# Placing tokens beside the second shared expert, gathering the first routed rows there, and block barriers without GpSimd's DMA drain

## The chip, the cores and the metric

One core of a Trainium2 chip runs the whole program in one launch. The metric is the device time of that launch in microseconds. "TensorE" (PE) multiplies, "VectorE" (DVE) and "ScalarE" (ACT) work elementwise, "GpSimd" (POOL) here mostly issues DMAs with indices, and "SyncE" (SP) issues plain DMAs.

## What is computed

Four sequences of 1024 tokens with 256 features pass two layers, each an attention and a feed-forward stage with experts. The change lies in the first feed-forward stage:

```python
logits = flat @ gate_w                                   # 4096 tokens, 16 experts
scores = softmax(logits) + gate_b
_, topi = top_k(scores, 2)                               # two experts per token
weights = take_along_axis(logits, topi)
capacity = ceil(4096 * 2 / 16 * 1.25)                    # 640 tokens per expert
def per_expert(gid, w1, w3, w2):
    wm = where(assigned to gid, its weight, -inf)
    vals, idx = top_k(wm, capacity)                      # the best 640 of them
    return idx, (silu(flat[idx] @ w1) * (flat[idx] @ w3) @ w2) * vals
out = zeros.at[idxs].add(ys)
shared = mean over 2 of  silu(flat @ sw1) * (flat @ sw3) @ sw2   # for every token
```

So every token passes two shared experts, and at most 640 tokens pass each of 16 routed experts. Which tokens an expert takes is settled by a threshold per expert (its 640th best logit) and, for equal logits, by the token's number.

## The kernel before

The program is a row of blocks (`nc.Block()`), each with one instruction stream per engine; at a block's end stands a barrier of all five engines, and each engine drains before it. In this barrier GpSimd also empties its DMA queue. Order inside a block is kept by semaphores: `then_inc` counts up, `wait_ge` waits.

The first layer's feed-forward goes so. `normalise` makes normalised rows, their transpose in two halves (`xh`, `xl`, a high part and the rest), and the logits; the rows also go to HBM (`xn_rows`). `route0` picks each token's two experts. `shared_expert(e=0)` runs over 8 blocks of 512 tokens, in each over 4 chunks of the hidden width: 32 units. For a unit TensorE makes two hidden products (`hidden`, 12 matmuls into `hb`), ScalarE the silu, VectorE the gating product and the low half `gl`, and TensorE multiplies back (`back`, 12 matmuls into `yb`). TensorE's order is `hidden` of the next unit, then `back` of the last one. When four units are through, VectorE adds `yb` to `x_sb` (`add`, at chunk 2 of the next block), and `back` at chunk 0 waits for that by `y_added`. Beside the first shared expert the threshold search runs, one bit per unit, so VectorE has more to do there and TensorE now and then waits for it.

Then comes placement, in two blocks of their own. `take` compares the keys with the threshold, counts what lies above, and gives each chosen token its rank within its expert: counts go to TensorE, which sums them over partitions by matmuls with `ones` and `before` (a triangle), and VectorE scans over the 32 token tiles (`prefix`). It does so twice, for equal logits and for all chosen. `slots0` adds the expert's base and picks, for each of a token's two choices, whether it was kept, its weight and its slot. Tensors there are 128 x 512 (16 experts x 32 tiles), float32.

`shared_expert(e=1)` follows with nothing beside it on VectorE. GpSimd meanwhile writes the slot table: it zeroes `table` in HBM, scatters the token numbers with 64 indirect DMAs, and reads the table back as `ids`.

`routed_experts` runs 16 experts of 5 tiles of 128 rows. GpSimd gathers the rows of an expert from `xn_rows` by `ids` into `xr` (`ex_rows`, two experts' worth, 5 indirect DMAs each); SyncE loads weights, ScalarE and VectorE split them and the transposed rows into two halves; TensorE turns the rows (`turn`), then `hidden` and `back`. ScalarE copies results, GpSimd stores them in `y_rows`, and at its end waits for the stores. The next stage, `combine_to_queries`, gathers from `y_rows` with 64 indirect DMAs. At the end of the program `sorted_experts` scatters the output and waits for it.

## Time and profile before

| | |
|---|---|
| median of 3 runs | 2782.74 us (2782.66 to 2790.05) |
| the profiled run | 2781.93 us |
| its span | 2780.1 us |
| TensorE matmuls busy | 2264.5 us (81%) |
| VectorE busy | 1894.0 us (68%) |
| ScalarE busy | 1222.5 us (44%) |
| GpSimd busy | 370.5 us (13%) |
| mean granted TensorE clock | 0.917 of full speed |

The busy shares are means over stages with different limits. The stretch that the change touches lies between 1204 us, where the first shared expert begins, and 1966 us, where the stage behind the routed experts begins; the end of the program is touched too. Register, branch and semaphore instructions are not counted as busy, so a barrier shows as idle time; a sequencer's DRAIN at a barrier has a row of its own in the view of the block's line.

### The profile page before, as it was taken

The numbers are of one execution on the slowest core, as the hardware profiler recorded it, in microseconds if no ns is written. First come the engines' busy times: TensorE is split into PE (matmuls) and PEld (weight loads), VectorE is DVE, ScalarE is ACT, GpSimd is POOL, SyncE is SP. The second block draws the span as 40 slices with busy tenths as digits, with TensorE's granted clock in tenths as the row PEclk, the third lists the DMA queues.
The fourth block names the chain that finished last, engine by engine and source line by source line (L and its number), as shares of the span: only waits on it lengthen the run. The fifth ranks groups of instructions, "written<-read, shape, count | busy, mean of one in ns | idle before, by whom it ended". The sixth has DMA issues, their size and how long they took to land. (4 is left out here: it accounts for less than half of the span.)

```text
span 2780.1 us, 39117 instructions
## 1 busy us (share of the span) xinstructions
PE 2264.5 (81%) x13112; PEld 1637.2 (59%) x13113; DVE 1894.0 (68%) x3490; ACT 1222.5 (44%) x2912; POOL 370.5 (13%) x390
## 2 busy tenths in 40 slices
PE   4899999999999998468859699999556777741697
PEld 3555555555555555357748599999333444431576
DVE  6888888888788877675553355555566888788333
ACT  3544544455444443221112255555456777731132
POOL 0000000000000000020037222221542011000243
PEclk8999999999999999778879899999777999975799
DMA  3666666666666667200000434442683212042231
GB/s 100 145 148 154 149 149 144 153 148 151 144 141 149 154 151 168 86 31 0 0 1 1 91 121 131 132 125 76 124 189 72 44 26 46 1 159 83 63 94 57
DMA packets 133251, 284.94 MB, mean 102 GB/s; under 512 B 28776, under 2 KB 67675, under 8 KB 133100
## 3 DMA queue, kind: packets, MB, share of 16 engines
q1 hardware_dynamic: 114903, 238.21, 35.9%
q0 software_dynamic: 16464, 44.18, 6.7%
q8 instruction: 83, 1.36, 0.2%
q10 hardware_dynamic: 1733, 0.64, 0.1%
q14 instruction: 68, 0.56, 0.1%
HBM read 87.90 MB, written 37.09 MB: 45 GB/s over the span
## 5 line engine op out<-in xcount | busy, mean ns | idle before, releaser
L457 ACT ACTIVATE probs<-tile,neg_max 128x1178 f32<-128x1178 f32 x256 | 318.8, 1246 | 473.2 <-DVE neg_max L546 473.2
L546 DVE TENSOR_REDUCE neg_max<-tile 128x1 f32<-128x1178 f32 x256 | 351.5, 1373 | 159.1 <-PE tile L293 158.9
L333 PE MATMUL out_acc<-probsT,v_pair 128*64 128x256 f32 (+1 forms) x2560 | 383.1, 399 | 28.8 <-DMA probsT<-probs_blocks 28.7
L555 DVE STREAM_TRANSPOSE probs_blocks<-probs 128x1152 f32<-128x1152 f32 x256 | 341.9, 1336 | 0.0
L292 PE MATMUL tile<-k_high_low,q_high_twice 128*128 128x512 f32 (+1 forms) x768 | 289.9, 378 | 7.4 <-ACT probs L457 7.4
L293 PE MATMUL tile<-k_high_low,q_low 128*128 128x512 f32 (+1 forms) x768 | 251.3, 357 | 0.0
L333 PEld LDWEIGHTS out_acc<-probsT,v_pair 128*64 128x64 f32 (+1 forms) x2560 | 141.8, 135 | 163.5 <-issue 84.9
L292 PEld LDWEIGHTS tile<-k_high_low,q_high_twice 128*128 128x128 f32 x768 | 145.2, 189 | 118.9 <-issue 89.9
L2084 ACT ACTIVATE c_exps<-c_s,c_neg_max 128x154 f32<-128x154 f32 x512 | 192.8, 405 | 31.5 <-DVE c_neg_max L2131 29.3
L1271 ACT ACTIVATE sh_gated<-sh_h 128x512 f32<-128x512 f32 x64 | 38.3, 599 | 283.9 <-PE sh_h L1172 283.9
L1532 DVE TENSOR_TENSOR ex_gated<-ex_gated,ex_h 128x256 f32<-128x256 f32 (+1 forms) x128 | 62.3, 487 | 146.4 <-ACT ex_gated L1489 146.4
L1170 PE MATMUL ex_h<-ex_x_hi,ex_w_hi 128*128 128x384 f32 (+1 forms) x512 | 159.5, 312 | 1.0 <-DVE ex_x_lo L1519 1.0
L293 PEld LDWEIGHTS tile<-k_high_low,q_low 128*128 128x128 f32 x768 | 146.6, 191 | 23.3
L1171 PE MATMUL ex_h<-ex_x_lo,ex_w_hi 128*128 128x384 f32 (+1 forms) x512 | 159.4, 311 | 0.0
L1172 PE MATMUL ex_h<-ex_x_hi,ex_w_lo 128*128 128x384 f32 (+1 forms) x512 | 159.2, 311 | 0.0
L1051 POOL MEMSET ones<- 128x128 f32 x1 | 0.2, 204 | 1127.5 <-POOLq L205 1127.5
L1170 PE MATMUL sh_h<-xT_hi,sh_w_hi 128*128 (+1 forms) x256 | 106.1, 414 | 46.6 <-PEq L1089 29.3
L2210 PE MATMUL c_s<-keys_stack,q_stack 97*128 97x308 f32 (+1 forms) x256 | 72.5, 367 | 70.4 <-ACT c_exps L2084 48.8
L1489 ACT ACTIVATE ex_gated<-ex_h 128x256 f32<-128x256 f32 (+1 forms) x128 | 56.1, 438 | 167.6 <-PE ex_h L1172 167.6
L2131 DVE TENSOR_REDUCE c_neg_max<-c_s 128x4 f32<-128x616 f32 x128 | 100.9, 793 | 28.7 <-PE c_s L2210 28.7
L2210 PEld LDWEIGHTS c_s<-keys_stack,q_stack 97*128 97x128 f32 x256 | 40.4, 197 | 128.6 <-ACT c_exps L2084 95.3
L2084 ACT ACTIVATION_READ_ACCUMULATOR c_exps<-c_s,c_neg_max 128x1 f32 x512 | 113.3, 221 | 0.0
(442 smaller groups left out, 5488.6 us busy)
## 6 DMA issues: line engine op xcount, KB each, us to landing
probsT<-probs_blocks SPq DMA_DIRECT2D x768, 144.0 KB, 3.7
probsT<-probs_blocks SPq DMA_DIRECT2D x256, 160.0 KB, 3.0
ex_stage<-in_L_ffn_ew SPq DMA_DIRECT2D x48, 512.0 KB, 3.8
y_rows<-ex_y POOLq DMA_DIRECT2D x16, 640.0 KB, 3.2
q_stack<-q_hi SPq DMA_DIRECT2D x16, 512.0 KB, 8.7
w_stage<-in_L_ffn_W SPq DMA_DIRECT2D x16, 512.0 KB, 3.9
x_sb<-in_x SPq DMA_DIRECT2D x4, 1024.0 KB, 13.8
xn_rows<-ln_rows SPq DMA_DIRECT2D x8, 512.0 KB, 2.9
```

The source lines that it names most:

```text
L292: pe.matmul(dst[:, a:a + n], qh[:, (t // 2) % 2, h, q], k1[:, par, h, a:a + n], start=True, stop=False)
L293: ins = pe.matmul(dst[:, a:a + n], ql[:, (t // 2) % 2, h, q], k1[:, par, h, a:a + n], start=False, stop=True)
L333: ins = pe.matmul(outp[h * DH:(h + 1) * DH, 0:256], v[0:rows(c), (t // 4) % 2, c, h * DH:(h + 1) * DH], pT[0:rows(c), t % 2, :, c, 2 * h:2 ...
L457: act.activation(probs[:, n % PROBS, 0:KEYS], tile[(5 * t + j) % 2][:, 0:KEYS], ACT.Exp, bias=neg_max[:, t % 2, j:j + 1], accum_out=sums[: ...
L546: dve.tensor_reduce(neg_max[:, t % 2, j:j + 1], tile[(5 * t + j) % 2][:, 0:KEYS], AX.X, ALU.max, negate=True).then_inc(maxed, 1)
L555: dve.transpose(pb[:, t % 2, :, 0:KC - 1, j, :].rearrange("p b c r -> p c b r"), probs[:, n % PROBS, 0:(KC - 1) * P].rearrange("p (c b r) ...
L1170: pe.matmul(out, w_hi, x_hi, start=first, stop=False)
L1171: pe.matmul(out, w_hi, x_lo, start=False, stop=False)
L1172: return pe.matmul(out, w_lo, x_hi, start=False, stop=last)
L2084: ins = act.activation(exps_sb[:, n, h, :], st[n % 2][:, h // 2, (h % 2) * S:(h % 2 + 1) * S], ACT.Exp, bias=neg[:, par, col], accum_out=s ...
L2131: dve.tensor_reduce(neg[:, par, n * 4:n * 4 + 4], st[n % 2][:, :, 0:2 * S].rearrange("p q (h s) -> p q h s", h=2), AX.X, ALU.max, negate=T ...
L2210: ins = pe.matmul(st[n % 2][:, q, 0:2 * S], qs[:, par, pair, n * P:(n + 1) * P], k, start=True, stop=True)
```

## The change

Every block is opened with `nc.Block(no_gpsimd_drain=True)`: its closing barrier has no drain of GpSimd. Where a block's last GpSimd work was covered by that drain alone, a wait is added. The blocks `take` and `slots0` are gone; a class `Placement` holds their instructions as two generators, one for VectorE and one for TensorE, which the second shared expert steps once per unit for 16 units; for that its first four blocks of tokens are written out instead of looped. `yb` shrinks from four PSUM banks to two, with two tiles in one bank, and placement's matmuls get the two that come free. GpSimd's scatters run by choice (32 for the first, 32 for the second), each half behind a semaphore of placement, and when the table is read back GpSimd gathers the rows of the first two routed experts in the same block, into `ex_rows`, which is now made early and whose room also stages the shared weights. `routed_experts` no longer gathers experts 0 and 1.

```diff
-        with nc.Block() as block:
+        with nc.Block(no_gpsimd_drain=True) as block:
...
+class Placement:
+    UNITS = 16
...
+    def vector(self, dve, banks):
...
+        def tile_prefix(n):
+            dve.wait_ge(self.totalled, n)
+            step.then(dve.tensor_copy(a[:, :, :], tiles[:, :].rearrange("p (e t) -> p e t", t=TT)))
+            step.then(dve.tensor_tensor_scan(flat(rank[:, :, :]), self.cst["keep"][:, :], flat(a[:, :, :]), 0.0, ALU.mult, ALU.add))
...
+        step.then(dve.tensor_tensor(rank[:, :, :], rank[:, :, :], th.hit[:, :, :], ALU.mult))
+        dve.tensor_tensor(chosen[:, :, :], chosen[:, :, :], rank[:, :, :], ALU.add).then_inc(self.counted, 1)
+        yield
+        dve.wait_ge(self.counted, 3)
+        tile_prefix(3)
+        yield
+        slot_prefix()
+        step.then(dve.tensor_tensor(rank[:, :, :], rank[:, :, :], th.spread(self.base[:, :]), ALU.add))
+        yield
+        for j, pick in enumerate((self.first, self.second)):
+            step.then(dve.tensor_tensor(self.t1[:, :, :], pick[:, :, :], te(chosen), ALU.mult))
+            step.then(dve.tensor_reduce(self.kept[:, j, :], self.t1[:, :, :], AX.X, ALU.add))
+            yield
+            step.then(dve.tensor_tensor(self.t1[:, :, :], self.t1[:, :, :], te(rank), ALU.mult))
+            step.then(dve.tensor_reduce(self.slot[:, j, :], self.t1[:, :, :], AX.X, ALU.add))
...
+            dve.tensor_copy(r["scatter"][:, j, :], self.kept[:, j, :]).then_inc(self.ready, 1)
+            yield
+        for j, pick in enumerate((self.first, self.second)):
+            step.then(dve.tensor_tensor(self.t1[:, :, :], pick[:, :, :], te(chosen), ALU.mult))
+            yield
+            step.then(dve.tensor_tensor(self.t1[:, :, :], self.t1[:, :, :], self.logits[:, :, :], ALU.mult))
+            step.then(dve.tensor_reduce(r["weight"][:, j, :], self.t1[:, :, :], AX.X, ALU.add))
+            yield
...
+    def tensor(self, pe, banks):
...
+        for n, counts in ((2, self.rank), (3, self.chosen)):
+            if n == 3:
+                yield
+                yield
+            pe.wait_ge(self.counted, n)
+            pe.matmul(within[:, :], before[:, :], flat(counts), start=True, stop=True)
+            pe.matmul(tiles[:, :], ones[:, :], flat(counts), start=True, stop=True).then_inc(self.totalled, 1)
+            yield
...
+        pool.wait_ge(self.lo_done, 6)
...
-                    for t in range(TT):
-                        for j in range(2):
+                    for j in range(2):
+                        pool.wait_ge(placement.ready, j + 1)
+                        for t in range(TT):
...
+                    for e_ in range(2):
+                        for j in range(NT0):
+                            pool.indirect_dma_start(out=xr[:, e_, j, :], out_offset=None, in_=xn_rows,
...
+            written = 1 if placement is None else Placement.UNITS // HC
...
+                        if placement is not None and isinstance(u, int):
+                            next(placing, None)
...
-                gather(0)
-                gather(1)
-                pool.wait_ge(turned, 3)
-                gather(2)
```

How VectorE's order changes in the second shared expert, at a unit behind which the additions stand. Before, in the loop over the blocks of tokens (`sh_gated` is the gating product, `sh_g_lo` the low half, `x_sb` the addition):

```order
L1298 REGISTER_ALU
L1299 TENSOR_TENSOR sh_gated<-sh_gated,sh_h 128x512 [waits sh1_silu]
L1284 TENSOR_TENSOR sh_g_lo<-sh_gated,sh_g_hi 128x512 [waits sh1_g_hi_done]
L1290 ISA [waits sh1_y_made]
L1290 SCALAR_TENSOR_TENSOR x_sb<-sh_y,x_sb 128x256
```

Now, at unit 5, at the end of the second block's second chunk (`pl_prefix_sum` is the copy of `tiles`, the row after it the scan):

```order
L1377 TENSOR_TENSOR sh_gated<-sh_gated,sh_h 128x512 [waits sh1_silu]
L1362 TENSOR_TENSOR sh_g_lo<-sh_gated,sh_g_hi 128x512 [waits sh1_g_hi_done]
L1165 COPY pl_prefix_sum<-sh_beside 128x512 [waits pl_totalled,pl_counted]
L1166 SCALAR_TENSOR_TENSOR slot_rank<-keep,pl_prefix_sum 128x512 [waits pl_step]
L1368 SCALAR_TENSOR_TENSOR x_sb<-sh_y,x_sb 128x256 [waits sh1_y_made,pl_step]
L1368 SCALAR_TENSOR_TENSOR x_sb<-sh_y,x_sb 128x256 x3
```

Copy and scan, with their wait for TensorE's totals, have moved between the low half and the additions.

TensorE's order at the second pair of prefix matmuls. Before, in `take`'s block and at the start of the second shared expert (`chosen` and `slot_rank` are the counts):

```order
L1030 MATMUL total<-count_part,ones 128x16 [waits take_counted]
L1031 MATMUL within<-slot_rank,before 128x512
L1032 MATMUL tile_totals<-slot_rank,ones 128x512
L1034 MATMUL within<-chosen,before 128x512 [waits take_counted]
L1035 MATMUL tile_totals<-chosen,ones 128x512
L999 UNCONDITIONAL_BRANCH
L1317 UNCONDITIONAL_BRANCH [waits barrier_Pool_Activation_PE_DVE_SP_release]
L1170 MATMUL sh_h<-xT_hi,sh_w_hi 128x512
```

Now, in the second shared expert at unit 5 (`sh_beside` are the two banks):

```order
L1237 MATMUL sh_h<-xT_hi,sh_w_hi 128x512
L1238 MATMUL sh_h<-xT_lo,sh_w_hi 128x512
L1239 MATMUL sh_h<-xT_hi,sh_w_lo 128x512
L1229 MATMUL sh_beside<-chosen,before 128x512 [waits pl_counted]
L1230 MATMUL sh_beside<-chosen,ones 128x512
L1423 MATMUL sh_y<-sh_w_hi,sh_g_hi 128x256 [waits sh1_y_added,sh1_g_lo_done,sh1_g_hi_done]
L1424 MATMUL sh_y<-sh_w_lo,sh_g_hi 128x256
```

The pair has moved from a block of its own to between `hidden` of unit 6 and `back` of unit 4, which waits for the addition (`sh1_y_added`).

GpSimd's order from the slot table on. Before:

```order
L1248 DMA slot_token<-zero_ids 128x80
L1252 DMA slot_token<-token,slot_or_beyond 10240x1 [waits software_dma0_0]
L1252 DMA slot_token<-token,slot_or_beyond 10240x1 x63
L1256 DMA slot_ids<-slot_token 128x16x5 [waits software_dma0_1]
L1244 UNCONDITIONAL_BRANCH [waits software_dma0_2]
L1425 UNCONDITIONAL_BRANCH [waits barrier_Pool_Activation_PE_DVE_SP_gather]
L1435 ISA x2
L1429 DMA ex_rows<-xn_rows,slot_ids 128x256 x10
L1429 DMA ex_rows<-xn_rows,slot_ids 128x256 [waits ex_turned]
L1429 DMA ex_rows<-xn_rows,slot_ids 128x256 x4
```

Now:

```order
L1317 DMA slot_token<-zero_ids 128x80
L1322 DMA slot_token<-token,slot_or_beyond 10240x1 [waits pl_slots_ready,software_dma0_0]
L1322 DMA slot_token<-token,slot_or_beyond 10240x1 x31
L1322 DMA slot_token<-token,slot_or_beyond 10240x1 [waits pl_slots_ready]
L1322 DMA slot_token<-token,slot_or_beyond 10240x1 x31
L1326 DMA slot_ids<-slot_token 128x16x5 [waits software_dma0_1]
L1330 DMA ex_rows<-xn_rows,slot_ids 128x256 [waits software_dma0_2]
L1330 DMA ex_rows<-xn_rows,slot_ids 128x256 x9
L1313 UNCONDITIONAL_BRANCH
L1512 UNCONDITIONAL_BRANCH [waits barrier_Pool_Activation_PE_DVE_SP_gather]
L1516 DMA ex_rows<-xn_rows,slot_ids 128x256 [waits ex_turned]
L1516 DMA ex_rows<-xn_rows,slot_ids 128x256 x4
```

Ten gathers have moved ahead of the barrier, and the scatters wait for the slots in two halves.

## Rows read from the trace of the kernel before

**Rows 1.** Windows of three stretches: PE, PEld, DVE, ACT, POOL busy; PEclk, DMA, GB/s.

```profile
1395.00:1430.00 35.00, 7.73 (x11) 2.90 (x11) 24.62 (x51) 0.00 (x0) 0.00 (x0) 0.61 0.00 0
1433.60:1566.30 132.70, 132.03 (x761) 116.47 (x759) 50.66 (x92) 35.88 (x64) 69.18 (x65) 1.00 0.02 1
1356.40:1361.80 5.40, 5.34 (x19) 4.79 (x20) 1.11 (x2) 0.00 (x0) 0.00 (x0) 0.50 0.00 0
```

**Rows 2.** Timeline at the seams around placement: start, us, engine, line, [idle <-releaser].

```profile
1393.87 1.42 DVE L1290 SCALAR_TENSOR_TENSOR x_sb<-sh_y,x_sb 128x256 f32<-128x256 f32 x4 [2.39 <-PE sh_y L1342]
...
1429.18 0.20 DVE L1164 CAST slot_or_beyond<-kept 128x64 int32<-128x64 f32 x1
...
1429.91 0.76 PE L1170 MATMUL sh_h<-xT_hi,sh_w_hi 128*128 128x512 f32 x1 [16.94 <-PEq L1144]
```

**Rows 3.** Groups by line from 1395 to 1430 us: busy us, mean ns | idle.

```profile
L1016 DVE TENSOR_TENSOR_SCAN slot_rank<-keep,prefix_sum 128x512 f32<-128x512 f32 x2 | 2.4, 1224 | 0.1
...
L1158 DVE TENSOR_TENSOR pick_value<-pick_chosen,slot_rank 128x512 f32<-128x512 f32 x2 | 2.1, 1029 | 0.1
...
L1035 PE MATMUL tile_totals<-chosen,ones 128*128 128x512 f32 x2 | 1.9, 1061 | 0.0
```

**Rows 4.** Timeline of the second shared expert: unit 8's activation, the last additions.

```profile
1465.26 0.60 ACT L1271 ACTIVATE sh_gated<-sh_h 128x512 f32<-128x512 f32 x1 [3.14 <-PE sh_h L1172]
...
1566.53 1.42 DVE L1290 SCALAR_TENSOR_TENSOR x_sb<-sh_y,x_sb 128x256 f32<-128x256 f32 x4 [2.50 <-PE sh_y L1342]
```

**Rows 5.** Timeline of the first shared expert: TensorE behind an addition.

```profile
1356.46 0.55 PE L1340 MATMUL sh_y<-sh_w_hi,sh_g_hi 128*128 128x256 f32 x1 [3.65 <-DVE x_sb L1290]
```

**Rows 6.** Timeline of GpSimd's slot table, and its sequencer's branch (line's own view).

```profile
1433.21 1.05 POOL L1252 DMA_INDIRECT slot_token<-token,slot_or_beyond  x1 [2.09 <-DMA slot_token<-zero_ids]
...
1519.78 0.98 POOL L1252 DMA_INDIRECT slot_token<-token,slot_or_beyond  x1 [0.30 <-issue]
...
1523.00 1.22 POOL L1256 DMA_DIRECT2D slot_ids<-slot_token  x1 [2.25 <-DMA slot_token<-token,slot_or_beyond]
...
L1244 POOLq COMPARE_BRANCH  x1: 38/38/38, 1527.4 to 1527.4; - x1
```

**Rows 7.** Timeline of one scatter beside VectorE.

```profile
1449.77 0.69 DVE L1284 TENSOR_TENSOR sh_g_lo<-sh_gated,sh_g_hi 128x512 fp32r<-128x512 f32 x1
1450.01 1.30 POOL L1252 DMA_INDIRECT slot_token<-token,slot_or_beyond  x1 [0.30 <-issue]
```

**Rows 8.** Timeline of the routed experts' start.

```profile
1568.22 1.40 SPq L1417 DMA_DIRECT2D ex_stage<-in_L_ffn_ew  x3
...
1576.87 1.23 DVE L1515 TENSOR_TENSOR ex_w_lo<-ex_stage,ex_w_hi 128x1024 fp32r<-128x1024 f32 x1 [0.80 <-ACT ex_w_hi L1461]
...
1581.73 0.95 POOL L1429 DMA_INDIRECT ex_rows<-xn_rows,slot_ids  x1 [0.30 <-issue]
...
1585.43 1.11 PE L1564 MATMUL ex_tb<-ident,ex_rows 128*128 128x128 f32 x4 [18.95 <-DMA ex_rows<-xn_rows,slot_ids]
...
1587.22 0.69 DVE L1519 TENSOR_TENSOR ex_x_lo<-ex_tb,ex_x_hi 128x512 fp32r<-128x512 f32 x1 [9.12 <-ACT ex_x_hi L1465]
...
1592.21 0.55 PE L1170 MATMUL ex_h<-ex_x_hi,ex_w_hi 128*128 128x256 f32 x1 [1.02 <-DVE ex_x_lo L1519]
```

**Rows 9.** Lines' own views: barriers' DRAINs (min/median/max ns); DMA issues by line.

```profile
L1408 ACTq DRAIN  x1: 961/961/961, 1952.4 to 1952.4; - x1
L1408 POOLq DRAIN  x1: 7891/7891/7891, 1957.1 to 1957.1; - x1
...
L2527 POOLq DRAIN  x1: 6585/6585/6585, 2773.3 to 2773.3; - x1
...
y_rows<-ex_y POOLq DMA_DIRECT2D x16, 640.0 KB, 3.2
ex_rows<-xn_rows,slot_ids POOLq DMA_INDIRECT x80, 4.5
```

**Rows 10.** Line's own view of the gathers behind the routed experts.

```profile
L1703 POOL DMA_INDIRECT cq_gathered<-y_rows,slot_or_zero x64: 948/954/3082, 1966.2 to 2055.6; - x64
```

More of the change, by code:

```diff
@@ L997, in take @@
         flat = lambda t: t.rearrange("p e t -> p (e t)")
[L999 removed]
+        with nc.Block(no_gpsimd_drain=True) as block:
             @block.vector
@@ L1242, in total @@
             return hb[m % 2][:, 0, 0:E0]
-        with nc.Block() as block:
+        with nc.Block(no_gpsimd_drain=True) as block:
             if e == 1:
@@ L1273, in block_ @@
                             g_high(u - 1, (m - 1) % HC)
-                block_(0)
-                with act.Fori(1, NB) as q:
+                for q in range(written):
+                    block_(q)
+                with act.Fori(written, NB) as q:
                     block_(q)
@@ L1309, in _ @@
                     th.count(dve, 0)
-                block_(0)
-                with dve.Fori(1, NB - 1) as q:
+                if placement is not None:
+                    placing = placement.vector(dve, banks)
+                for q in range(written):
+                    block_(q)
+                with dve.Fori(written, NB - 1) as q:
                     block_(q)
@@ L1355, in block_ @@
                             th.total(pe, u, total(m))
+                        if placement is not None and isinstance(u, int):
+                            next(placing, None)
                         if m:
@@ L1359, in block_ @@
                             back(u - 1, q - 1, HC - 1)
+                if placement is not None:
+                    placing = placement.tensor(pe, banks)
                 hidden(0, 0, 0)
-                block_(0)
-                with pe.Fori(1, NB - 1) as q:
+                for q in range(written):
+                    block_(q)
+                with pe.Fori(written, NB - 1) as q:
                     block_(q)
@@ L1406, in width @@
             return BL[v // HC][1] * P
-        with nc.Block() as block:
+        with nc.Block(no_gpsimd_drain=True) as block:
             @block.sync
@@ L2525, in all_steps @@
                 step(j, j % R)
-        with nc.Block() as block:
+        with nc.Block(no_gpsimd_drain=True) as block:
             @block.gpsimd
@@ L2704, in build @@
                     shared_expert(nc, io, cst, x_sb, xh, xl, ws, 0, th, table, ids, r["scatter"], sw0)
-                    take(nc, cst, th, key, E0, CAP0, chosen, rank)
-                    slots0(nc, logits, first, second, chosen, rank, r)
-                    shared_expert(nc, io, cst, x_sb, xh, xl, ws, 1, th, table, ids, r["scatter"], sw0)
+                    placement = Placement(nc, c4, cst, th, key, logits, first, second, chosen, rank, r)
+                    shared_expert(nc, io, cst, x_sb, xh, xl, ws, 1, th, table, ids, r["scatter"], sw0, placement, xn_rows, xr)
                 inputs = ContextInputs(nc, c3, io)
-                routed_experts(nc, io, ident, xn_rows, ids, y_rows, sw0, inputs)
+                routed_experts(nc, io, ident, xn_rows, ids, y_rows, sw0, inputs, xr)
                 sb = lambda n, s, d=F32: c3.enter_context(nc.sbuf_tensor(n, s, d))
```

124 lines of the change are left out of this document (75 added, 49 removed).

## Prediction

> **What bounds the kernel now.** I read the windows of the stretches first, then the timeline at the seams, then the groups of the stretch that the change moves, and last the sequencers' own rows for the barriers. The span is 2780.1 us and the profiled run took 2781.93, so 1.83 us lie around the span. Between the two shared experts stands a stretch in which only VectorE works: in 35 us TensorE is busy 7.7 us, GpSimd not at all, and no DMA runs [rows 1]. It begins when the first expert's last addition ends (1393.87 + 1.42 = 1395.29) and ends when the second expert's first matmul starts, at 1429.91, 0.53 us behind the last placement instruction [rows 2]. The second expert is set by TensorE, busy 132.0 of 132.7 us, with VectorE busy 50.7 [rows 1]. Its end, 1566.53 + 1.42 = 1567.95 [rows 4], lies far behind GpSimd's 64 scatters and the read of the slot table, over at 1527.4 [rows 6]. The routed experts then begin slowly: weights are asked for at 1568.22, but TensorE's first transposes wait until 1585.43 for gathered rows, and the first matmul of an expert starts at 1592.21 [rows 8]. Lastly GpSimd drains its queue at the block ends: 7.89 us behind the routed experts, when ScalarE, the last of the others, has drained within 1 us of 1952.4, and 6.59 us at the very end [rows 9].
>
> **The change, step by step.**
>
> *Placement moved.* The blocks of `take` and `slots0` vanish. The second expert's first matmul then comes 0.53 us behind 1395.29, at S = 1395.82, which is 34.1 us earlier than 1429.91 [rows 2].
>
> *What placement costs inside the second expert.* Its 32 units take TensorE some 4.2 us each (1429.91 to 1566.53, the first slower); VectorE is free for 62% of that [rows 1], 2.6 us, so most placement instructions (0.69 to 1.22 us, two or three to a unit [rows 3, 7]) hide there. Four things do not. First, TensorE's own additional matmuls: one small total (about 0.3) and two pairs `within`/`tiles`. A matmul of a pair was busy 1.9 us [rows 3], in a stretch whose granted clock was 0.61 on the mean [rows 1]: a pair takes 1.9 at half of that time, 2.3 at 0.61 of it, and I take 2.0. Together 4.3. Second, in unit 5 TensorE runs the second pair and then stands before `back`, which waits for `y_added`; VectorE adds only after it has copied `tiles` (0.69), scanned (1.22 [rows 3]) and added four tiles (1.42 [rows 4]), with some 0.35 of semaphores: a stall of 3.7 us. Third, the clock: the search in the first expert causes stalls of just this kind, 3.65 us of waiting for the addition [rows 5], and behind one the granted clock was 0.50, that is 1.2 instead of 2.4 GHz, in the next 5.4 us of matmuls [rows 1]: 2.7 us lost. Fourth, two shorter waits in the third and fourth block, where picks (1.03, once with a reduction of 0.69) stand ahead of the additions: 1.5 together. So the expert lasts 138.0 (1429.91 to 1567.95) + 4.3 + 3.7 + 2.7 + 1.5 = 150.2 us and would end at 1546.0. Bounds of these additions: nothing for stall, clock and short waits below (4.3), 16 above, if the clock also falls at the start, where it costs some 1.8 today.
>
> *GpSimd's chain becomes the end of this block.* The scatters now wait for the slots. The first choice's slots are ready in unit 8. That unit's activation starts 35.35 us after the expert's first matmul [rows 4]; the matmuls, stall and clock ahead of it add 4.3 + 3.7 + 2.7: 46.05. Then come the activation 0.6, gating product and low half 1.3, pick and reduction with gaps 1.8, and four small instructions of 0.2 [rows 2] with gaps 0.9: 50.7. The second choice's slots come two units later, long before 32 scatters are through. The 64 scatters took from 1433.21 to 1519.78 + 0.98, 87.55 us [rows 6]. A scatter takes 0.98 us, but 1.30 where VectorE started a low half (two inputs in SBUF) just before it [rows 7]. Behind unit 8 the placement brings six more instructions with two SBUF inputs (four of 1.03, two of 0.69); at 0.32 each that is 1.9, so 89.5; held through all six it would be 4 x 1.03 + 2 x 0.69 = 5.5. By the Trainium skill, page SBUF — State Buffer, section Who interferes with whom, an instruction of VectorE with two inputs in SBUF and one of GpSimd that reads SBUF exclude each other, and the second waits until the first has finished; [rows 7] agrees with a wait and shows 0.32 of it, and with the rule's full wait the sum would be 2750. Then, as before, 2.25 from the last scatter to the read of the table and 4.4 until that read is through [rows 6], and ten gathers at 0.95 + 0.30 [rows 8], 12.5. With 0.3 to wake up and 0.3 for the barrier the block ends 50.7 + 0.3 + 89.5 + 2.25 + 4.4 + 12.5 + 0.3 = 160.0 us after S, at 1555.8. GpSimd is late by some 10 us, and everyone waits for it. The routed experts begin at 1555.8 instead of 1568.22: **12.4 us gained** of the 34.1.
>
> *Rows gathered there.* The wait until 1585.43 vanishes. What is late next are the weights: the third one's low half starts at 1576.87 and takes 1.23, so 9.9 us after the block's start; VectorE's order puts all three weights ahead of the first low half of rows, 0.69, so 10.6; from the end of that instruction before, 1587.22 + 0.69, to the first matmul it was 4.3 [rows 8]. So 14.9 instead of 1592.21 - 1568.22 = 24.0: **9.1 us gained**. Bounds: 8 if a weight lands later, 10.5 if the absent gathers let it land sooner. The experts behind it are TensorE's and shift as they are.
>
> *No drain.* At the routed experts' end the others have finished before GpSimd; it still waits for its stores, and only the drain behind that goes: **7.9**. At the program's end likewise **6.6** [rows 9]. Other drains lie under other work: that of the second expert's block would have come onto its path now and is gone too. The explicit waits added in `SharedWeights.low` and in context attention end before other engines do, so I cost them at nothing; without that cover the first costs at most a GpSimd subtraction, under 3 us. What a queue never emptied does to later DMAs, no row shows. Below, nothing. Above, the drain's own price: 7891 ns for 80 gathers and 16 stores is 82 ns each [rows 9], and paid at issue by the 64 gathers of the next stage, which set its pace, 5.3 us. I take nothing, since the routed block already issues 96 DMAs without a drain between them.
>
> *Staging in `ex_rows`, two PSUM banks for `y`, four blocks written out:* the same instructions of the same size, no further waits, and no stall at the loop's branches in the second expert before: nothing.
>
> **Sum.** 12.4 + 9.1 + 7.9 + 6.6 = 36.0 us. Against the profiled run 2781.93 - 36.0 = 2745.9; the median shown is 0.8 higher, so 2746.7. I say **2746.5**.
>
> **Rivals.**
>
> *GpSimd is not last.* If no scatter is held up (64 x 1.28 = 82, 7.5 less) and the clock does not fall (2.7 less), the chain ends about when the expert itself does. The block then ends at 1546 and the time is 2736.5. For it: a scatter that nothing holds takes 0.98 [rows 6]. Against: VectorE makes a low half in every unit, and one was enough to hold a scatter [rows 7].
>
> *The missing drains bring nothing:* what they did is done at the next issues, or in a wait at the end. Then 14.5 come back: 2761. For it: 82 ns per DMA look like real work. Against: nothing in this program reads the queue's state behind the last block. The Trainium skill, page VectorE: DVE Perf Modes, section The DRAIN you can't avoid, has the boilerplate drains of all five engines at a constant 12 ns or so, by which a drain's removal is worth nothing and the time is 2761. [rows 9] disagrees: 7.89 and 6.59 us.
>
> *Scatters held by whole instructions:* 5.5 instead of 1.9 us, 2750; against it, the held scatter of [rows 7] lost 0.32.
>
> *Slower than before:* the 64 gathers behind the routed experts set their stage's pace, 1.40 us each from 1966.2 to 2055.6; one of them took 3.08 us, the median 0.95 [rows 10]. If a queue never emptied makes each wait for room, 0.56 us more each eats all 36; at the longest one's price, 2.1 more, it is 136 and the time 2883. For it: these gathers follow 162 undrained DMAs (66 + 10, 70 gathers, 16 stores) where they followed none. Against: 96 undrained DMAs in the routed block already.
>
> *No change at all* would need a second expert 30 us longer; nothing points there.
>
> **Chances.** About 0.3% (8 us) is what a measurement of this kernel can tell from no change. Forecast, with its own range 2741 to 2752: 0.60. GpSimd not last: 0.10. Drains bring nothing: 0.14. Scatters held whole: 0.08. Something between these: 0.04. No change 0.01, slower 0.03. Faster is thus 0.96. The range runs from the first rival to the second, 2736 to 2763.
>
> **What would show it.** In the profile after: the second expert's first matmul 0.5 us behind the first's last addition; one wait of TensorE of about 3.7 us for the addition in its second block, with the clock at 0.5 behind it; the first scatter 51 us after that matmul, the last gather at about 160, with TensorE idle some 10 us before; weights as the releaser of the routed experts' first matmul, 15 us after the block's start; the next stage's first instruction 0.5 us after the wait for the stores; the span ending 1.5 us after the last output has landed. The prediction is wrong if the scatters start much later or grow, if later GpSimd DMAs lengthen, or if VectorE makes TensorE wait in more than one block.

## The result, and the profile of the changed kernel

The changed kernel took 2745.84 us in the median of four runs (2744.41 to 2748.14), the kernel before 2782.7 beside it (2780.28 to 2790.05); the ratio is 0.9862, with a 95% interval of 0.9848 to 0.9876. 2746.5 had been forecast, in a range of 2736 to 2763. The profiled run took 2748.14 and has a span of 2746.4 us, 33.7 less than before. The sum came out, but two of its terms did not, and context attention, where the change adds only two waits of GpSimd at the end, took another 7.9. This is the sum by stages, each between two events that both traces have:

| stretch | before | after | gained | forecast |
|---|---|---|---|---|
| start to the second shared expert's first matmul | 1429.91 | 1395.76 | 34.1 | 34.1 |
| from there to the first weight's issue (the block's end) | 138.3 | 150.1 | -11.8 | -21.7 |
| from there to the routed experts' first matmul | 24.0 | 20.3 | 3.7 | 9.1 |
| routed experts, to their last `back` | 359.6 | 358.9 | 0.7 | 0 |
| from there to the next stage's first gather | 14.3 | 6.1 | 8.2 | 7.9 |
| from there to the first score matmul of context attention | 133.1 | 132.3 | 0.8 | 0 |
| context attention, first to last score matmul | 321.0 | 328.9 | -7.9 | 0 |
| from there to the last output's issue | 350.7 | 351.4 | -0.7 | 0 |
| from there to the span's end | 9.2 | 2.6 | 6.6 | 6.6 |

**The seam and the expert.** The timeline of the changed kernel answers to [rows 2]: start, us, engine, line, and in brackets the idle time and what ended it.

```profile
1393.95 1.41 DVE L1368 SCALAR_TENSOR_TENSOR x_sb<-sh_y,x_sb 128x256 f32<-128x256 f32 x4 [2.39 <-PE sh_y L1425]
...
1395.76 0.47 PE L1237 MATMUL sh_h<-xT_hi,sh_w_hi 128*128 128x512 f32 x1 [1.85 <-PEq L1313]
```

The first matmul follows 0.40 us behind the first expert's last addition. In unit 5 TensorE then waits as foretold; this is the timeline of VectorE's copy, scan and additions and of TensorE behind them:

```profile
1426.36 0.69 DVE L1165 COPY pl_prefix_sum<-sh_beside 128x512 f32<-128x512 f32 x1 [4.08 <-PE sh_beside L1230]
...
1427.09 1.23 DVE L1166 TENSOR_TENSOR_SCAN slot_rank<-keep,pl_prefix_sum 128x512 f32<-128x512 f32 x1
...
1428.35 1.42 DVE L1368 SCALAR_TENSOR_TENSOR x_sb<-sh_y,x_sb 128x256 f32<-128x256 f32 x4
...
1429.91 0.35 PE L1423 MATMUL sh_y<-sh_w_hi,sh_g_hi 128*128 128x256 f32 x1 [3.65 <-DVE x_sb L1368]
```

The pair `within`/`tiles` ran from 1424.37 to 1426.26, 1.9 us, and `back` waited 3.65 for the addition. Behind it the clock is low for a while. These are windows of the changed kernel (busy us of PE, PEld, DVE, ACT, POOL; then PEclk, DMA share, GB/s), to be read beside the third of [rows 1]:

```profile
1430.00:1434.00 4.00, 4.00 (x17) 3.66 (x18) 2.94 (x5) 0.00 (x0) 0.00 (x0) 0.57 0.00 0
1436.00:1445.50 9.50, 9.50 (x59) 8.48 (x59) 7.16 (x13) 3.26 (x6) 0.00 (x0) 1.00 0.01 2
```

The granted clock was 0.57 in the first 4 us behind the wait and 1.00 from 1436 on. The waits of TensorE in the whole expert, by releaser (us in total, times, the longest), show three behind the additions:

```profile
PE sh_y L1423 <- DVE x_sb L1368: 5.2, 3, 3.7
```

Two more, then, of 1.5 together, which is what the prediction had put down for the third and fourth block.

**GpSimd's chain.** This is the timeline of the first and the last scatter, the read of the table and the first gather, beside [rows 6]:

```profile
1445.52 1.05 POOL L1322 DMA_INDIRECT slot_token<-token,slot_or_beyond  x1 [48.57 <-DVE slot_or_beyond L1207]
...
1533.67 0.98 POOL L1322 DMA_INDIRECT slot_token<-token,slot_or_beyond  x1 [0.30 <-issue]
...
1539.09 1.22 POOL L1326 DMA_DIRECT2D slot_ids<-slot_token  x1 [4.45 <-DMA slot_token<-token,slot_or_beyond]
...
1543.65 1.01 POOL L1330 DMA_INDIRECT ex_rows<-xn_rows,slot_ids  x1 [3.33 <-DMA slot_ids<-slot_token]
```

The first scatter comes 49.8 us behind the expert's first matmul (forecast 51.0), the 64 take 89.1 (89.5). The read of the table then waits 4.45 instead of 2.25, and the first gather starts 147.9 behind that matmul where 147.2 had been forecast. So far the chain runs as the prediction said.

**The block's end.** Here it does not. The timeline around it:

```profile
1544.12 1.41 DVE L1368 SCALAR_TENSOR_TENSOR x_sb<-sh_y,x_sb 128x256 f32<-128x256 f32 x4 [2.48 <-PE sh_y L1425]
...
1544.96 0.96 POOL L1330 DMA_INDIRECT ex_rows<-xn_rows,slot_ids  x1 [0.30 <-issue]
...
1545.88 1.50 SPq L1504 DMA_DIRECT2D ex_stage<-in_L_ffn_ew  x3
...
1546.23 0.95 POOL L1330 DMA_INDIRECT ex_rows<-xn_rows,slot_ids  x1 [0.31 <-issue]
...
1555.69 1.17 POOL L1330 DMA_INDIRECT ex_rows<-xn_rows,slot_ids  x1 [0.30 <-issue]
```

The expert's own end is 1544.12 + 1.41 = 1545.53, SyncE asks for the routed experts' weights at 1545.88, which lies behind the barrier, and GpSimd goes on gathering until 1556.86. GpSimd's sequencer, whose own instructions have the mark POOLq, did not wait for these gathers. At the barrier it waits for the other engines' reports and then releases them, and it did so at 1545.7 and 1545.8, just behind VectorE's report at 1545.6 and 11 us before the last gather was through. The line's own view has these two and the two of the barrier before, with the first and the last start:

```profile
L1313 POOLq EVENT_SEMAPHORE  x4: 17/17/17, 1395.5 to 1545.8; - x4
```

That the sequencer runs far ahead of the engine can be seen in the scatters as well. The line's own view has the small instruction that the sequencer executes itself for each scatter, and the scatters:

```profile
L1322 POOLq MOVE  x64: 29/29/29, 1444.7 to 1516.5; - x64
L1322 POOL DMA_INDIRECT slot_token<-token,slot_or_beyond x64: 978/980/1502, 1445.5 to 1533.7; - x64
```

The last MOVE is 17 us ahead of the last scatter; 13 of the 64 scatters start behind it.

**The routed experts' start.** The timeline, beside [rows 8]:

```profile
1557.49 1.11 PE L1649 MATMUL ex_tb<-ident,ex_rows 128*128 128x128 f32 x4 [13.41 <-DMA ex_rows<-xn_rows,slot_ids]
...
1559.00 1.06 ACT L1546 ACTIVATE ex_w_hi<-ex_stage 128x1024 fp32r<-128x1024 f32 x1 [4.23 <-DMA ex_stage<-in_L_ffn_ew]
...
1560.09 1.22 DVE L1600 TENSOR_TENSOR ex_w_lo<-ex_stage,ex_w_hi 128x1024 fp32r<-128x1024 f32 x1 [4.06 <-ACT ex_w_hi L1546]
...
1566.21 0.55 PE L1237 MATMUL ex_h<-ex_x_hi,ex_w_hi 128*128 128x256 f32 x1 [1.02 <-DVE ex_x_lo L1604]
```

TensorE's first turn still waits for gathered rows, until 1557.49 (before: 1585.43), since they are gathered beside the weights, not ahead of them; then ScalarE waits for the third weight until 1559.00, 13.1 us behind the first weight's issue, and splits it ahead of the rows. The first matmul comes 7.2 behind that, at 1566.21.

**The barriers without a drain.** The lines' own views of the routed experts' block and of the last block, beside [rows 9], and the timeline of the next stage's first gather and of the last output:

```profile
L1495 POOLq COMPARE_BRANCH  x1: 38/38/38, 1930.2 to 1930.2; - x1
...
L2614 POOLq COMPARE_BRANCH  x1: 33/33/33, 2746.1 to 2746.1; - x1
```

```profile
1931.25 1.01 POOL L1788 DMA_INDIRECT cq_gathered<-y_rows,slot_or_zero  x1 [3.79 <-POOLq L1495]
...
2743.82 0.98 POOL L2626 DMA_INDIRECT out_x<-s_y,sorted_place  x1 [0.84 <-DVE s_y L2668]
```

The wait for the stores ends at 1930.2 and the next gather starts at 1931.25; the wait for the outputs ends at 2746.1, at the end of the span.

### The profile page after: what moved, and what is told of

Same layout as the page of the kernel before. It is cut to its first block and busy times, and to the rows that moved or that the text cites. A ratio compares the mean times of both kernels' runs of the same rounds, so it can differ in the third digit from the quotient of the medians.

```text
span 2746.4 us, 39056 instructions
## 1 busy us (share of the span) xinstructions
PE 2279.7 (83%) x13112; PEld 1645.0 (60%) x13113; DVE 1892.5 (69%) x3482; ACT 1222.2 (45%) x2912; POOL 371.1 (14%) x390
## 5 line engine op out<-in xcount | busy, mean ns | idle before, releaser
L546 DVE TENSOR_REDUCE neg_max<-tile 128x1 f32<-128x1178 f32 x256 | 351.3, 1373 | 159.2 <-PE tile L293 159.0
```

The lines of the kernel that those rows point to most:

```text
L546: dve.tensor_reduce(neg_max[:, t % 2, j:j + 1], tile[(5 * t + j) % 2][:, 0:KEYS], AX.X, ALU.max, negate=True).then_inc(maxed, 1)
```

## The experiments

Nearly all terms are read from traces, relative to the second shared expert's first matmul S, because S itself lay anywhere between 1391.3 and 1395.8 in executions of kernels that do not differ ahead of it, as large as some of the effects. In the changed kernel the routed experts' first matmul is at S + 170.5, in another execution of it at S + 169.2 (below), so about a microsecond of that is chance.

Two theories stand against each other. **A:** without the drain, the barrier is passed by GpSimd's sequencer while its gathers still lie in the engine's queue; the block ends with the expert. **B:** something else let the block end early, and the gathers' place ahead of the barrier is what is worth the 9.1 us.

**The drain put back in that one block** (`drain_second_shared`).

```diff
-        with nc.Block(no_gpsimd_drain=True) as block:      # shared_expert
+        with nc.Block(no_gpsimd_drain=e == 0) as block:
```

> The changed kernel (2745.8 us), with GpSimd's drain put back in the second shared expert's block alone. Theory A, that without a drain the barrier is passed by GpSimd's sequencer while its ten gathers are still in its queue: with the drain GpSimd reports only when the gathers are through (1556.9) and 76 DMAs of 82 ns are drained (6.2), so the block ends at about 1563.2 instead of 1545.9, the first matmul of the routed experts follows 14.9 later at 1578.1 instead of 1566.2, and the time is 2757.7. Theory B, that the early end of the block has another cause and the drain does not matter for it: the block still ends at about 1546 and the time is 2745.8.

Measured: 2756.88 us, ratio to before 0.9905 (0.9886 to 0.9923). The line's own view has the drain (duration in ns, start):

```profile
L1313 POOLq DRAIN  x1: 20924/20924/20924, 1538.8 to 1538.8; - x1
```

and the timeline the last gather, the block's end and what follows, with the third weight ahead of the first matmul:

```profile
1549.87 0.96 POOL L1330 DMA_INDIRECT ex_rows<-xn_rows,slot_ids  x1 [0.30 <-issue]
...
1559.92 1.39 SPq L1504 DMA_DIRECT2D ex_stage<-in_L_ffn_ew  x3
...
1559.96 1.09 PE L1649 MATMUL ex_tb<-ident,ex_rows 128*128 128x128 f32 x4 [20.09 <-PEq L1313]
...
1567.75 1.06 ACT L1546 ACTIVATE ex_w_hi<-ex_stage 128x1024 fp32r<-128x1024 f32 x1 [1.31 <-DMA ex_stage<-in_L_ffn_ew]
...
1574.95 0.55 PE L1237 MATMUL ex_h<-ex_x_hi,ex_w_hi 128*128 128x256 f32 x1 [1.02 <-DVE ex_x_lo L1604]
```

The drain starts while the first gather runs and holds the barrier until 1559.7, 8.9 us behind the last gather's end. The block ends at S + 168.4 (167.4 expected) and the first matmul follows 15.0 behind, at S + 183.5. A holds and B falls. But for the drain's own time, this kernel is also the one that the prediction had in mind: the rows are there, the first turn starts with the block, and weights to first matmul take 15.0 us, where it had worked out 14.9.

**The gathers moved back behind the barrier** (`gathers_behind_barrier`).

```diff
-                    for e_ in range(2):          # in shared_expert
-                        for j in range(NT0):
-                            pool.indirect_dma_start(...)
...
+                gather(0)                         # in routed_experts
+                gather(1)
                 pool.wait_ge(turned, 3)
```

> The changed kernel with the ten gathers moved back behind the barrier, no drains. Theory A (the barrier does not wait for the gathers in GpSimd's queue, so that they lie beside the weights' loads in either place): they start about 1.3 us behind the barrier, at 1547.2 instead of 1543.65, and the routed experts' first matmul moves by that 3.5: 2749.3. Theory B (gathers ahead of the barrier take their whole length out of the routed experts' start, the prediction's 9.1): 2755.

Measured: 2747.44 us, 0.9869 (0.9851 to 0.9888), not to be told from the changed kernel by time. The timeline:

```profile
1543.36 1.01 POOL L1511 DMA_INDIRECT ex_rows<-xn_rows,slot_ids  x1 [6.46 <-POOLq L1313]
...
1561.12 1.12 PE L1646 MATMUL ex_tb<-ident,ex_rows 128*128 128x128 f32 x4 [20.24 <-DMA ex_rows<-xn_rows,slot_ids]
...
1567.88 0.55 PE L1237 MATMUL ex_h<-ex_x_hi,ex_w_hi 128*128 128x256 f32 x1 [1.02 <-DVE ex_x_lo L1601]
```

With S at 1392.51 the first gather is at S + 150.9, 3.0 later; the first turn is 6.9 later, at S + 168.6, and the first matmul 4.9 later, at S + 175.4 (6.2 against the other execution). Neither number hit. 4.9 is nearer to A's 3.5 than to B's 9.1, and 6.2 lies halfway, so this run alone would not decide between them. The place of the gathers in the code is worth some 5 to 6 us of the 9.1: GpSimd starts them about when it is ready in both places.

**All drains put back** (`all_drains`), the moved work alone.

```diff
-        with nc.Block(no_gpsimd_drain=True) as block:      # in every block
+        with nc.Block() as block:
```

> The changed kernel with GpSimd's drain at every block, so the moved placement and gathers alone. Theory A: 8.2 at the routed experts' end, 6.6 at the program's end and 11.9 at the end of the second shared expert come back: 2745.8 + 26.7 = 2772.5. Theory B: the second shared expert's end is not touched by it, 2760.6.

Measured: 2768.48 us, 0.9952 (0.9936 to 0.9969). The lines' own views of two of its drains (the first of the x2 is that of the first shared expert):

```profile
L1313 POOLq DRAIN  x2: 34/10556/21077, 1203.4 to 1542.5; - x2
...
L1495 POOLq DRAIN  x1: 7086/7086/7086, 1942.6 to 1942.6; - x1
```

The block ends behind a drain of 21.1 us, the routed experts' first matmul is at S + 183.2, the next stage waits 7.1 and the program's end 6.6. So nearly two thirds of the change's gain hang on the missing drains: the moved work with the drains in place gives 0.5%, all of it 1.4%.

**Only the drains taken out of the kernel before** (`before_no_drains`).

```diff
-        with nc.Block() as block:      # in every block of the kernel before
+        with nc.Block(no_gpsimd_drain=True) as block:
...
+        pool.wait_ge(self.lo_done, 6)
...
+                pool.wait_ge(v_placed, 2 * NG)
+                pool.wait_ge(biased, NG)
```

> The kernel before with GpSimd's drain taken out of every block (and the waits that the change adds for it), placement and gathers as before. Theory A: the drains at the routed experts' end and at the program's end go, 8.0 + 6.6, and no other: 14.6 less, 2768. The second shared expert's block gains nothing there, since its drain ended 35 us before the expert. Rival, that drains bring nothing: 2782. If the context attention, 5 to 8 us longer in every variant of the changed kernel so far than before (321.0 from its first to its last score matmul), is longer for the missing drains, it is so here too and the time is some 7 more; if it is so for the changed kernel's other code and layout, it is 321 here.

Measured: 2768.49 us, 0.9934 (0.9912 to 0.9956). The timeline of the next stage's first gather:

```profile
1955.54 1.01 POOL L1704 DMA_INDIRECT cq_gathered<-y_rows,slot_or_zero  x1 [3.79 <-POOLq L1409]
```

It comes 8.2 us sooner behind the last `back` than before, the span's end 6.6 sooner behind the last output. The rival falls. Missing drains alone give 0.7% and moved work alone 0.5%, both together 1.4%: the moved work brings a third drain onto the path, that of the second shared expert's block, 21.1 us in `all_drains`, where the 5.5 us of the kernel before ended 35 us ahead of the expert. Context attention took 325.8 us, neither the 321.0 of before nor the 328.9 of the changed kernel.

**A drain behind the routed experts alone** (`drain_routed`), for what a drain pays for.

```diff
-        with nc.Block(no_gpsimd_drain=True) as block:      # routed_experts
+        with nc.Block() as block:
```

> The changed kernel with the drain put back behind the routed experts alone. If a drain pays 82 ns for each DMA that GpSimd issued since the last drain, whatever block it was in, it now pays for 66 + 10 + 70 + 16 = 162 of them, 13.3 us, and the time is 2759.1. If it pays for its own block's 86 only, 7.1 us and 2752.9; if it is a fixed price, 7.9 and 2753.7.

Measured: 2750.57 us, 0.9887 (0.9864 to 0.991). The line's own view:

```profile
L1495 POOLq DRAIN  x1: 7999/7999/7999, 1926.3 to 1926.3; - x1
```

8.0 us behind 162 DMAs that nothing had drained: not 13.3, so the price does not pile up over blocks, and not the 7.1 of these 86 in `all_drains` either. It is what a fixed price of 7.9 would give, but other drains of this program took 5.5, 6.6 and 7.1, so the price is not fixed either. What sets it behind DMAs that nothing had drained stays open.

**The additions ahead of placement in unit 5** (`add_before_placing`).

```diff
-                        if m == 2 and due(q):
+                        early = placement is not None and isinstance(q, int) and q == 1
+                        if m == 2 and due(q) and not early:
                             add(q - 1)
...
+                        if m == 1 and early:
+                            add(q - 1)
                         if placement is not None and isinstance(u, int):
                             next(placing, None)
```

> The changed kernel, in whose second block the additions of y stand ahead of copy and scan at unit 5 instead of behind them. If the prediction's price is right, 3.7 of stall and 2.7 of low clock behind it, the expert's end and the slots come 6 us sooner; the first scatter, 49.8 behind the second shared expert's first matmul, comes at about 43.5, and as GpSimd's chain sets the routed experts' start now, the first routed matmul comes 6 sooner too: 164.4 instead of 170.45, the time 2740. Rival, that the stall only moves to the next unit's wait for the gated products: at most 2 us.

Measured: 2741.4 us, 0.9835 (0.9803 to 0.9867). The timeline of the first scatter, the first turn and the first routed matmul:

```profile
1437.47 1.05 POOL L1322 DMA_INDIRECT slot_token<-token,slot_or_beyond  x1 [43.15 <-DVE slot_or_beyond L1207]
...
1548.06 1.12 PE L1652 MATMUL ex_tb<-ident,ex_rows 128*128 128x128 f32 x4 [12.03 <-DMA ex_rows<-xn_rows,slot_ids]
...
1557.77 0.55 PE L1237 MATMUL ex_h<-ex_x_hi,ex_w_hi 128*128 128x256 f32 x1 [1.02 <-DVE ex_x_lo L1607]
```

With S at 1393.13 the expert's end is at S + 144.4 instead of 149.8, the first scatter at S + 44.4 instead of 49.8, the first routed matmul at S + 164.6 instead of 170.5. TensorE waits for the additions twice, 1.5 together, and no longer in unit 5. Stall and low clock behind it cost 5.4 us, where the prediction had priced them at 6.4, and within a microsecond all of it comes through at the routed experts. Rows and weights both come that much sooner, so the run does not tell which of them sets the start. By its stages this version is ahead of both kernels; its time cannot be told from the changed kernel's, as the intervals of the ratios overlap.

**DMAs that share the engines** (`context_inputs_later`, and on top of it `second_gather_later`).

```diff
                 load(0, True)
+                load(1, False)
                 following.load(sp)
-                with sp.Fori(1, E0) as e:
+                with sp.Fori(2, E0) as e:
```

```diff
-                    for e_ in range(2):          # in shared_expert
+                    for e_ in range(1):
...
+                pool.wait_ge(turned, 1)           # in routed_experts
+                gather(1)
                 pool.wait_ge(turned, 3)
```

> The changed kernel, with SyncE's six loads of the context's inputs moved behind the weights of the second routed expert. Theory A, that the routed experts' start is now set by DMAs that share the engines (three weights, ten gathers and six loads landing together): the third weight, which landed 13.1 us behind the first weight's issue, and the first five gathers land some 3 us sooner, and the first routed matmul comes some 2 to 3 us sooner behind the second shared expert's first matmul than 170.45. Rival, that the gathers set it by their issue alone: no change, 170.4.

> As context_inputs_later, and the second routed expert's five gathers moved behind the first turn of the first one's rows, so that only three weights and five gathers share the DMA engines at the start. Theory A: another 1 to 3 us sooner at the first routed matmul, if the second expert's rows still come in time. Rival, that the place of those gathers costs nothing: as context_inputs_later.

Measured: 2744.88 us, 0.9842 (0.981 to 0.9875), and 2745.33, 0.9849 (0.9817 to 0.9881). The first routed matmul is at S + 169.3 and S + 168.2. The first is no better than the other execution of the changed kernel (169.2), so that the six loads hold up the start is not shown. The second is one more ahead there, no more than chance, and loses more behind it: its routed experts take 364.8 us instead of 358.9.

**Slots a unit earlier, and the third weight last** (`slots_a_unit_earlier`, `third_weight_last`), both on top of `add_before_placing` and `context_inputs_later`.

```diff
         step.then(dve.tensor_tensor(rank[:, :, :], rank[:, :, :], th.spread(self.base[:, :]), ALU.add))
-        yield
```

```diff
-                for g in range(3):
+                for g in range(2):
                     w_high(0, 0, g)
                 for g in range(3):
                     x_high(0, 0, g)
+                w_high(0, 0, 2)
```

The second has the same edit in VectorE's stream, and TensorE waits for two weights ahead of the first `hidden` and for the third ahead of the first `back`.

> A version meant to be faster: add_before_placing with the context's loads later (as context_inputs_later), and placement's step of unit 6 joined with that of unit 7, so that the first choice's slots are ready a unit (4.2) sooner. Theory A (GpSimd's chain from slots to rows sets the routed experts' start): first scatter at about 40.2 instead of 44.35 behind the second shared expert's first matmul, the routed experts' first matmul at 164.6 - 1.2 - 4.2 = 159.2; the weights, asked for at 144.7, may hold it at 160 to 161. Time some 2736. Rival, that joining the steps makes TensorE wait for VectorE in unit 6 and takes it back: 163 or later.

> As slots_a_unit_earlier, and for the first routed expert the third weight is split behind the rows instead of ahead of them (the hidden products don't need it). Theory A, that behind the chain the third weight's landing is what the rows' split waits for: another 2 us sooner at the first routed matmul, 157 to 158. Rival, that the rows still land last: no change against slots_a_unit_earlier.

Measured: 2742.41 us, 0.9856 (0.9841 to 0.9871), and 2740.19, 0.9848 (0.9835 to 0.9862). The timeline of the first: a new wait of TensorE, the first turn, and the third weight:

```profile
1442.29 0.36 PE L1425 MATMUL sh_y<-sh_w_hi,sh_g_hi 128*128 128x256 f32 x1 [2.10 <-DVE x_sb L1367]
...
1541.31 0.66 PE L1652 MATMUL ex_tb<-ident,ex_rows 128*128 128x128 f32 x4 [2.65 <-DMA ex_rows<-xn_rows,slot_ids]
...
1553.02 1.06 ACT L1549 ACTIVATE ex_w_hi<-ex_stage 128x1024 fp32r<-128x1024 f32 x1 [2.10 <-DMA ex_stage<-in_L_ffn_ew]
```

The joined step is late for the additions of the third block: TensorE waits 2.10 us there, the expert ends at S + 147.8 instead of 144.4, and the weights are asked for that much later. The rows are there at S + 149.0, 6 us sooner than in `add_before_placing`, but the third weight, split 12.6 us behind the first weight's issue, holds the first matmul at S + 167.9, where 159.2 had been hoped for. The timeline of the second, first turn, second weight and first matmul:

```profile
1540.26 0.66 PE L1654 MATMUL ex_tb<-ident,ex_rows 128*128 128x128 f32 x4 [2.58 <-DMA ex_rows<-xn_rows,slot_ids]
...
1548.58 1.06 ACT L1549 ACTIVATE ex_w_hi<-ex_stage 128x1024 fp32r<-128x1024 f32 x1 [2.08 <-DMA ex_stage<-in_L_ffn_ew]
...
1555.79 0.55 PE L1236 MATMUL ex_h<-ex_x_hi,ex_w_hi 128*128 128x256 f32 x1 [1.02 <-DVE ex_x_lo L1608]
```

With the third weight out of the way it is the second one, 9.1 us behind the first weight's issue, that ScalarE splits ahead of the rows, and the first matmul is at S + 164.5, where `add_before_placing` had it, instead of 157 to 158. So once the rows are early, the weights set the start, and nothing was gained by going on.

**Both kernels once more** (`after_again`, `before_again`), with no edit.

> The changed kernel once more, for the spread of its stages from one execution to another. If the context attention's length (328.9 in the profile of the changed kernel, 321.0 in that of the kernel before) belongs to the kernel, it is within 1 us of 328.9; if it is chance, it may lie anywhere between 321 and 330. The routed experts' first matmul comes 170.5 behind the second shared expert's in both cases.

> The kernel before once more, for the same question: within 1 us of 321.0 if the length belongs to the kernel, between 321 and 330 if it is chance. The routed experts' first matmul comes 162.3 behind the second shared expert's in both cases.

Measured: 2742.81 and 2787.04 us, one execution each. The line's own view of the score matmuls (min, median, max ns, first and last start): the kernel before in the first execution and in the second,

```profile
L2210 PE MATMUL c_s<-keys_stack,q_stack x256: 299/386/628, 2099.2 to 2420.2; 97*128 97x308 f32 x64, 97*128 x64
```

```profile
L2210 PE MATMUL c_s<-keys_stack,q_stack x256: 299/387/627, 2097.9 to 2422.4; 97*128 97x308 f32 x64, 97*128 x64
```

and the changed kernel in the same order:

```profile
L2297 PE MATMUL c_s<-keys_stack,q_stack x256: 300/387/625, 2063.5 to 2392.4; 97*128 97x308 f32 x64, 97*128 x64
```

```profile
L2297 PE MATMUL c_s<-keys_stack,q_stack x256: 299/387/627, 2061.9 to 2387.0; 97*128 97x308 f32 x64, 97*128 x64
```

That is 321.0 and 324.5, 328.9 and 325.1 us: one kernel differs from itself by 3.5 to 3.8. The routed experts' first matmul is at S + 162.5 and S + 169.2. Over all traces the three with placement in blocks of its own have 321.0 to 325.8, mean 323.8, the eleven of the changed kernel and its variants 323.7 to 329.5, mean 327.2. The means differ by 3.5, so 4.4 of the 7.9 are spread between executions; whether the 3.5 belong to the change stays open. The length goes with TensorE's granted clock between the first and the last score matmul: 0.97 in the shortest, 321.0, 0.95 or 0.96 in those of 323.7 to 325.1, and 0.93 or 0.94 in all from 325.8 on. Why it was lower in some executions, no run shows.

## Why the prediction came out, and which step of it failed

**Right, or nearly, in size:** the 34.1 of the seam; the expert's length (its own end was forecast at 150.2 behind S and lay at 149.8), with the stall of 3.7, the two short waits of 1.5 and the pair's 2.0; the first scatter and the scatters' 89.5; both drains, 8.2 and 6.6 measured for 7.9 and 6.6. The clock's 2.7 came to 1.7: 4 us at 0.57 of full speed, and 1.00 from 1434 on. The prediction named it a sign of being wrong if VectorE makes TensorE wait in more than one block, while its own sum held 1.5 us of such waits; three blocks have them, so that sign went against the sum and tells nothing.

The scatters' additional 1.9 came nearly out, 1.6, but not as six more held ones: 20 were held where 17 had been. Each lost what was left of VectorE's instruction when it started, less 0.11 to 0.13 us. In [rows 7] the low half had 0.45 us left and the scatter lost 0.32; the longest scatter of the changed kernel, 1.50 us, started at 1451.03 with 0.64 us of a pick left and lost 0.52. So [rows 7] already showed a wait to the end of the instruction, and the prediction's 5.5 for the rival of scatters held whole counted whole instructions where only their rest is lost.

The rival that drains bring nothing is refuted by `before_no_drains`. The prediction had put beside it the 12 ns of the Trainium skill, page VectorE: DVE Perf Modes, section The DRAIN you can't avoid; that figure is for the drains of the preamble and postamble that stand around a kernel, and does not bear on a drain at a block's barrier. GpSimd's took 5.5 to 7.9 us here behind 66 to 96 DMAs that were through, and 0.03 where its block had given it nothing to do (the first of the x2 in `all_drains`). The slower rival is refuted as well. The gathers behind the routed experts keep their price without a drain, as the line's own view of the changed kernel shows beside [rows 10]:

```profile
L1788 POOL DMA_INDIRECT cq_gathered<-y_rows,slot_or_zero x64: 947/953/1852, 1931.3 to 2020.3; - x64
```

**The step that failed** is the end of *GpSimd's chain becomes the end of this block*: "GpSimd is late by some 10 us, and everyone waits for it." The chain is as late as forecast (the gathers end at S + 161.1, forecast 159.7), but nobody waits for it at the barrier. The prediction took the last gather's end for the moment at which GpSimd reports, though the change had removed the drain, the very thing that makes the two the same. The Trainium skill, page Perfetto Trace Analysis, section DMA Instruction — SWDGE (GPSIMD), has the sequencer free for its next instruction once a DMA has been pushed into the wait queue; the trace agrees, with GpSimd's part in the barrier at 1545.7 and 1545.8 amid gathers that end at 1556.9, and `drain_second_shared` shows it by its opposite. The block ended at S + 150.1 instead of S + 160.0: 9.9 us better. That is the block's end of the rival *GpSimd is not last*, but not by its cause: the scatters were held and the clock fell, and the chain did end last.

**What followed from it.** The prediction's 14.9 us from the block's start to the first matmul rested on rows that lie ready. They were not: weights and rows came in together, and it took 20.3, 5.4 worse. The first turn waited until S + 161.7, but what held the first matmul was the third weight: the matmul follows its split by 7.2 us here and in `drain_second_shared`, and the split came 13.1 us behind the first weight's issue here and 7.8 there. Late rows alone would have made it some 18.4, an estimate from the first turn, 11.6 behind the block's start, and the 6.8 that the kernel before needs from there.

That the weights land later because gathers run beside them is argued, not shown. With the gathers through before the weights were asked for, the split came at 7.0 and 7.8 (`all_drains`, `drain_second_shared`). In the changed kernel and its other variants it came at 10.8 to 13.1, but for `third_weight_last`, which splits it behind the rows. In the kernel before, though, whose gathers run beside the weights too, it came at 7.6 in one execution and 11.0 in the other.

So the two errors, 9.9 better and 5.4 worse, both follow the step that failed, the second in part by argument. They have opposite signs, and 4.5 of gain was left over. The 7.9 that context attention lost, more than half of it spread between executions, turned that into a sum close to the forecast. The time was met, in part, by accident.

**Left open.** The last scatters landed later than before (the read waited 4.45 instead of 2.25). The drains are not the cause, since in `all_drains` the read comes as late behind the last scatter, 4.2, and in `before_no_drains` it does not, 2.2. Whether the order by choice is, was not tried.

## What to carry to other kernels

A barrier without the engine's drain is a barrier of sequencers: what GpSimd has queued runs on into the next block, so work ahead of it neither holds the block open nor is finished when the next begins. Take the moment at which an engine reports from its sequencer's rows, not from its last instruction's end, and when a change removes a drain, ask first what the drain had been waiting for. Where a forecast's sum comes out, compare it stage by stage all the same, against a second execution of the same kernel.

## What the runs showed of the hardware

GpSimd's drain behind DMAs that were all through took 5.45 us for 66 (line L1244 of the kernel before), 6.59 for 80 (its line L2527), 7.09 for 86 (L1495 in `all_drains`) and 7.89 for 96 (L1408 before): 82 ns each. Behind 162 undrained ones it took 8.0 (`drain_routed`), and where no drain came at all, no row shows the price paid elsewhere. GpSimd's sequencer ran 17 us, 13 scatters, ahead of the engine. A scatter that started with 0.27 us or more of a VectorE instruction with two inputs in SBUF still to run ended some 0.85 us behind that instruction's end, after 1.13 to 1.50 us instead of 0.98. Of executions of the same kernel, context attention's length differed by 3.5 to 3.8 us, with a granted clock of 0.93 to 0.97.
